# The routing logits of a fused attention and expert kernel as three products of high and low halves, with the order of pieces and all tables of places redrawn

## The chip, the cores and the metric

The kernel runs on one core of a Trainium2 chip. The metric is the device time of one execution in microseconds (us), the median of several. Lower is better. TensorE is called PE (its weight loads PEld), VectorE DVE, ScalarE ACT, GpSimd POOL, and the engine that issues the DMAs SP.

## What is computed

Inputs are `x` and `ctx`, each 32 sequences of 64 tokens of width 128, in fp32. Four stages run one after the other, each added to `x`:

```python
def _L0_xattn_ref(q, k, v):              # decaying running sum of k*v along the sequence, times q
    ...
def _L0_ffn_ref(x, ...):                 # routed experts: 8 experts x 64 slots
    xn = rmsnorm(x, norm_gamma)
    sn = rmsnorm(slot_embeds, slot_norm_gamma)
    logits = jnp.einsum('bnd,esd->bnes', xn, sn)
    dispatch = jax.nn.softmax(logits, axis=1)                          # over the tokens
    combine = jax.nn.softmax(logits.reshape(b, n, e * s), axis=-1)     # over the slots
    slots = jnp.einsum('bnd,bnes->besd', xn, dispatch)
    h = gelu(jnp.einsum('besd,edh->besh', slots, w1) + b1)
    eo = jnp.einsum('besh,ehd->besd', h, w2) + b2
    out = jnp.einsum('bmd,bnm->bnd', eo.reshape(b, e * s, DIM), combine)
    return out
def _L1_xattn_ref(query, key, value, ...):   # 16 heads of 8; a small net on score statistics gives a temperature
    ...
def _L1_ffn_ref(x, ...):                     # layer norm, 128 -> 512, silu, 512 -> 128, weights dequantised
    ...
x = x + _L0_xattn_ref(_layernorm(x), ctx, ctx)
x = x + _L0_ffn_ref(_layernorm(x), ...)
x = x + _L1_xattn_ref(_layernorm(x), ctx, ctx, ...)
x = x + _L1_ffn_ref(_layernorm(x), ...)
```

## The kernel before

The 2048 tokens are worked on in 8 groups of 256 (four sequences, two tiles of 128 tokens). A group passes through five stages: `route` (first attention, norms, logits, both softmaxes and the slots), the experts, `turn` (the combine weights transposed), `attend` (second attention) and `feed` (last feed-forward). The stages are staggered: in iteration `it` the experts work on group `it`, and beside them run `route` of group `it + 1`, `turn` of group `it`, `attend` of group `it - 1` and `feed` of group `it - 2`. Iteration -1 has only the route of group 0 and the preparation of the constants (the prologue). Iterations 8 and 9 have only what is left of `attend` and `feed` (the epilogue). Iterations 2 to 5 are a loop in the program, the others are written out.

Every engine runs its own program in order, and the engines wait for one another by semaphores. The order within an engine is a table written by hand. The expert work of an iteration is cut into 32 pieces, `ORDER`: `("first", n)` is half an expert's first product (two outputs, each by `product`, which is six matmuls of 256 columns), named F0 to F15 below; `("second", p, b)` is a quarter of the second product of a pair of experts, S00 to S33; and after them comes the combining product, OUT. `STEPS_AT` says for each engine and stage ahead of (ACT: behind) which piece each step of that stage stands. A change of the tables changes only who stands behind whom.

In a full iteration PE runs, before the change: V, F0, F1, K, CT, F2, F3, y2T, h3T, r, F4, Q, u, F5, ctxT, F6, S00, S01, scores of tile 0, S02, S03, F7, F8, scores of tile 1, S10 to S13, z, xnT, F9, F10, **LT**, F11, hid1, F12, hid2, **L**, S20, t, S21, S22, S23, PT0, F13, F14, PT1, D, F15, av0, slots, S30, av1, S31, S32, aoT, S33, o, OUT. Here r, ctxT, xnT, LT, L, D and slots belong to the route of the next group, h3T, u and z to `feed`, CT to `turn`, and the others to `attend`.

The two products of the change are both of the normed tokens with the 512 normed slots. LT (line 625) gives the logits with the slots in the partitions, four fp32 matmuls of 256 columns; L (line 631) gives them with the tokens in the partitions, two fp32 matmuls of 512 columns. The trace has two records for each fp32 matmul. DVE takes the maxima of LT and subtracts them (LD, lines 1106 and 1107), ACT takes the exponential (exD, line 869), DVE divides by the sums (DT, lines 1116 to 1118), and PE transposes the result (D, line 639). From L, DVE takes the row maxima (nmC, line 1097) and ACT makes C (line 876). The operand `xnT` comes from PSUM by one ACT copy (line 865), and `snT` by another, once (line 830).

`product` (lines 525 to 529) is already used for the experts' first product: an operand is kept as a high half rounded to the 4-byte type `fp32r` and a low half, which is the rest; three matmuls, high by high, high by low and low by high, are added up in PSUM, and low by low is left out.

In `attend` the small net stands between hid1 and PT0: hid1, hid2 and t are tiny products on PE, h1 and h2 are Gelus on ACT, zt is on DVE (lines 1208 and 1209), inv_t is on ACT (line 921), then DVE scales the scores (Dt, line 1213), ACT takes the exponential (P, line 925) and PE transposes it (PT, line 740). ACT has to load a table whenever it changes between Gelu, Exp and Silu.

## Time and profile before

| | us |
|---|---|
| median of 3 runs | 462.84 (462.35 to 463.53) |
| profiled execution | 462.18, its span 460.2 |
| PE busy in the span | 427.3 (93%) |
| DVE busy | 350.0 (76%) |
| ACT busy | 311.4 (68%) |
| POOL busy | 56.2 (12%) |

A row of the timeline gives the start, the duration, the engine, the line, the operation, output<-input, shapes and the number of instructions merged (x8), and, in brackets, how long the engine had stood idle and whom it waited for. Matmuls are pipelined and their shown ends are modelled, so the cost of a matmul in a stream is read from start to start and not from its duration. A row of a stretch gives its start and end, its length, then the busy time of PE, PEld, DVE, ACT and POOL with the number of instructions, then `PEclk`, the DMA share and GB/s. `PEclk` is the clock that PE was granted, 1.00 for 2.4 GHz and 0.50 for 1.2 GHz.

### The profile page before, as it was taken

To read this page: it belongs to the slowest core of one execution; us is meant where nothing else is said; L and a number is where in the kernel's file an instruction comes from. 1 tells how busy PE (TensorE), PEld (TensorE's weight loads), DVE (VectorE), ACT (ScalarE), POOL (GpSimd) and SP (SyncE) were. 2 spreads that over 40 slices of the span, in tenths; PEclk is the share of its full clock that TensorE was granted. 3 is DMA by queue.
4 is the path that set the end of the run, shared out by engine and by line. 5 is a ranking of instruction groups with operands and counts; after the bars stand their busy time and mean duration, and the time that the engine had idled before them with its cause. 6 is when DMAs were issued, how large, how long until landed. Compare 5 with 4: busy or idle time off the path is not lost.

```text
span 460.2 us, 12158 instructions
## 1 busy us (share of the span) xinstructions
PE 427.3 (93%) x4828; PEld 361.9 (79%) x4828; DVE 350.0 (76%) x878; ACT 311.4 (68%) x589; POOL 56.2 (12%) x100
## 2 busy tenths in 40 slices
PE   6589999999999999999999999999999999897396
PEld 4369888878988797988887898888887898785285
DVE  4848658986988877986898787987898686638662
ACT  3465746894878847893978757883888577742551
POOL 5000003000220023001210022001300040001012
PEclk9869999999999999999999999999999999999699
DMA  3950000000001000100001000100000000000000
GB/s 112 326 163 26 2 1 24 1 2 1 2 1 36 1 1 0 34 0 0 0 0 34 0 0 0 34 0 1 2 2 13 1 3 1 14 1 1 0 1 23
DMA packets 15361, 10.00 MB, mean 22 GB/s; under 512 B 1078, under 2 KB 13920, under 8 KB 15328
## 3 DMA queue, kind: packets, MB, share of 16 engines
q1 hardware_dynamic: 15328, 9.53, 7.0%
q8 instruction: 24, 0.39, 0.4%
q14 instruction: 9, 0.07, 0.1%
HBM read 8.48 MB, written 1.05 MB: 21 GB/s over the span
## 4 chain that ended last, share of the span: by engine, by line
PE 80%; ACT 8%; DVE 6%; SPq 2%; issue 2%; DMA 2%; POOL 0%; ACTq 0%; DVEq 0%; POOLq 0%
PE pair L598 20%; PE hid L527 8%; PE hid L528 6%; PE hid L529 6%; PE mix L746 3%; PE at L706 3%; PE at L740 3%; PE ra L631 3%; PE mix L570 3%; PE at L795 2%; PE at L625 2%; PE mix L807 2%; ACT C L876 2%; PE ra L660 2%; PE hid L651 2%
## 5 line engine op out<-in xcount | busy, mean ns | idle before, releaser
L851 ACT ACTIVATE hT<-hid,vecs 128x256 f32<-128x256 f32 x256 | 103.4, 474 | 67.8 <-PE hid L529 66.9
L598 PEld LDWEIGHTS pair<-w,hT 128*64 128x64 f32 x2048 | 110.7, 137 | 24.7 <-issue 20.0
L598 PE MATMUL pair<-w,hT 128*64 128x128 f32 x2048 | 124.3, 275 | 0.2 <-ACT hT L851 0.2
L527 PE MATMUL hid<-slotsT_hi,w_hi 128*128 128x256 f32 x256 | 82.7, 323 | 3.2 <-DVE slotsT_lo L1131 2.3
L528 PE MATMUL hid<-slotsT_lo,w_hi 128*128 128x256 f32 x256 | 72.7, 284 | 0.0
L529 PE MATMUL hid<-slotsT_hi,w_lo 128*128 128x256 f32 x256 | 72.5, 283 | 0.0
L527 PEld LDWEIGHTS hid<-slotsT_hi,w_hi 128*128 128x128 f32 x256 | 49.1, 192 | 8.7 <-issue 5.4
L528 PEld LDWEIGHTS hid<-slotsT_lo,w_hi 128*128 128x128 f32 x256 | 49.2, 192 | 0.5
L529 PEld LDWEIGHTS hid<-slotsT_hi,w_lo 128*128 128x128 f32 x256 | 49.0, 191 | 0.0
L497 POOL TENSOR_TENSOR f_pow<-f_pow_in,power 128x4 f32<-128x4 f32 x8 | 8.1, 1017 | 257.8 <-DVE f_pow_in L1246 257.8
L1060 DVE TENSOR_TENSOR eo<-pair,b_all 128x512 f32<-128x512 f32 x32 | 21.9, 683 | 14.1 <-PE pair L598 14.1
L1191 DVE TENSOR_REDUCE mx<-at 128x16 f32<-128x1024 f32 x15 | 18.4, 1225 | 16.5 <-PE at L706 16.5
L851 ACT ACT_TABLE_LOAD x22 | 28.2, 1283 | 0.4
L1213 DVE TENSOR_TENSOR Dm<-Dm,inv_t 128x1024 f32<-128x1024 f32 x16 | 18.9, 1222 | 2.9 <-ACT inv_t L921 2.9
L740 PE MATMUL at<-ident,exps 128*128 128x128 f32 x120 | 15.8, 275 | 4.3 <-ACT exps L925 4.3
L1198 DVE TENSOR_REDUCE s<-exps 128x16 f32<-128x1024 f32 x16 | 19.3, 1208 | 0.0
L1196 DVE TENSOR_REDUCE s<-exps 128x16 f32<-128x1024 f32 x16 | 19.3, 1208 | 0.0
L925 ACT ACTIVATE exps<-Dm 128x1024 f32<-128x1024 f32 x16 | 16.9, 1057 | 3.2 <-DVE Dm L1213 2.6
L911 ACT ACTIVATE exps<-Dm 128x1024 f32<-128x1024 f32 x16 | 16.8, 1050 | 3.2 <-DVE Dm L1192 3.1
L1192 DVE TENSOR_TENSOR Dm<-at,mx 128x1024 f32<-128x1024 f32 x15 | 18.4, 1225 | 0.5
L1171 DVE TENSOR_SCALAR KM<-KT,head 128x256 f32<-128x256 f32 x64 | 18.8, 364 | 0.0
L740 PEld LDWEIGHTS at<-ident,exps 128*128 128x128 f32 x120 | 13.2, 140 | 6.0 <-ACT exps L925 3.1
(225 smaller groups left out, 820.4 us busy)
## 6 DMA issues: line engine op xcount, KB each, us to landing
exps<-in_L_ffn_w SPq DMA_DIRECT2D x4, 512.0 KB, 6.3
w<-in_L_ffn_w SPq DMA_DIRECT2D x4, 512.0 KB, 7.5
ctx_in<-in_ctx SPq DMA_DIRECT2D x8, 128.0 KB, 2.2
x_in<-in_x SPq DMA_DIRECT2D x8, 128.0 KB, 2.1
out<-res SPq DMA_DIRECT2D x8, 128.0 KB, 1.8
KM<-in_L_ffn_fc_q SPq DMA_DIRECT2D x2, 256.0 KB, 4.6
KM<-in_L_ffn_fc_scales SPq DMA_DIRECT2D x2, 256.0 KB, 5.0
Dm<-in_L_ffn_slot_embeds SPq DMA_DIRECT2D x1, 256.0 KB, 3.3
```

What stands on the lines that cost most here:

```text
L527: pe.matmul(out, lhsT[0], rhs[0], start=True, stop=False)
L528: pe.matmul(out, lhsT[0], rhs[1], start=False, stop=False)
L529: return pe.matmul(out, lhsT[1], rhs[0], start=False, stop=True)
L598: ins = pe.matmul(pair[64 * k:64 * k + 64, 128 * b:128 * b + 128], hT[:, p, k, c, 64 * b:64 * b + 64], w2[:, 2 * p + k, c, :], start=(c == ...
L740: ins = pe.transpose(tile_banks(g, j)[:, 128 * c:128 * c + 128], P[:, j, 2 * c:2 * c + 2, :], ident[:, :])
L851: ins = act.activation(hT[:, e // 2, e % 2, c, :], hid[half][:, TOK * (c % 2):TOK * (c % 2) + TOK], ACT.Gelu, bias=vecs[:, C_B1 + HC * e + ...
L1060: dve.tensor_tensor(eo[:, p, :, :], pair[:, :].rearrange("p (b d) -> p b d", b=GB), b2_all[:, p, :].unsqueeze(1).to_broadcast([128, GB, D] ...
L1171: ins = dve.tensor_scalar(KM[:, :, h, :], KT[:, :].rearrange("p (b n) -> p b n", b=GB), head8[:, h:h + 1], None, ALU.mult)
L1191: link(dve.tensor_reduce(mx[:, j, :], sc, AX, ALU.max))
L1196: dve.tensor_reduce(s1[:, j, :], e1[:, j, :, :], AX, ALU.add)
L1198: ins = dve.tensor_reduce(s2[:, j, :], e2[:, j, :, :], AX, ALU.add)
L1213: dve.tensor_tensor(Dm[:, j, :, :], Dm[:, j, :, :], inv_t[:, j, :].unsqueeze(2).to_broadcast([128, H, S]), ALU.mult).then_inc(s["Dt_ready" ...
```

## The change

Both LT and L are computed by `product`. For that the operands are split. ACT writes `xnT_hi` and `snT_hi` where it wrote `xnT` and `snT`, and two DVE instructions are new: one for each group, `xnT_lo` (128x256, PSUM minus `xnT_hi`), and one in all, `snT_lo` (128x512). LT and L wait for the low halves. `ORDER` is redrawn: F7 and F8 now stand behind S00, and F9 and F10 around the scores of tile 1. All of `STEPS_AT` is redrawn.

In a full iteration PE now runs: V, F0, F1, K, CT, F2, F3, y2T, r, F4, Q, h3T, F5, F6, S00, u, F7, F8, scores of tile 0, S01, S02, S03, scores of tile 1, F9, ctxT, xnT, F10, S10 to S13, z, **LT**, F11, hid1, F12, hid2, S20, t, **L**, S21, S22, S23, PT0, F13, F14, PT1, av0, D, F15, slots, S30, av1, S31, S32, aoT, S33, o, OUT.

The diff, without the hunk that lists the semaphores' names:

```diff
@@ -64,30 +64,30 @@
 
 FIRSTS = 2 * E
 ORDER = [("first", 0), ("first", 1), ("first", 2), ("first", 3), ("first", 4), ("first", 5), ("first", 6), ("second", 0, 0),
-         ("second", 0, 1), ("second", 0, 2), ("second", 0, 3), ("first", 7), ("first", 8), ("second", 1, 0), ("second", 1, 1), ("second", 1, 2),
-         ("second", 1, 3), ("first", 9), ("first", 10), ("first", 11), ("first", 12), ("second", 2, 0), ("second", 2, 1), ("second", 2, 2),
+         ("first", 7), ("first", 8), ("second", 0, 1), ("second", 0, 2), ("second", 0, 3), ("first", 9), ("first", 10), ("second", 1, 0),
+         ("second", 1, 1), ("second", 1, 2), ("second", 1, 3), ("first", 11), ("first", 12), ("second", 2, 0), ("second", 2, 1), ("second", 2, 2),
          ("second", 2, 3), ("first", 13), ("first", 14), ("first", 15), ("second", 3, 0), ("second", 3, 1), ("second", 3, 2), ("second", 3, 3)]
 PIECES = len(ORDER)
 
 
 
 STEPS_AT = {
-    "pe": {"attend": (0, 2, 4, 5, 9, 13, 20, 21, 22, 25, 27, 28, 29, 31, 32), "feed": (4, 5, 17), "turn": (2,),
-           "route": (4, 6, 17, 19, 21, 27, 28, 28), "later_consts": (3, 26), "first_route": (7, 11, 23, 23, 26, 26, 26, 26),
-           "first_consts": (16, 16), "last_attend": (0, 0, 0, 0, 3, 3, 4, 19, 24, 24, 28, 29, 29, 30, 30),
-           "last_feed": (24, 29, 32)},
-    "dve": {"attend": (0, 0, 0, 3, 6, 6, 9, 13, 14, 15, 18, 18, 21, 23, 26, 31, 32), "feed": (0, 1, 16), "turn": (0,),
-            "route": (0, 4, 5, 8, 11, 16, 17, 17, 17, 19, 21, 21, 30, 30), "later_consts": (3, 15), "split_later": (7, 12),
-            "first_route": (0, 0, 0, 0, 1, 15, 15, 15, 15, 15, 15, 20, 32, 32), "first_consts": (0, 0),
-            "split_first": (24, 26), "last_attend": (0, 0, 1, 6, 6, 6, 6, 8, 8, 24, 24, 24, 27, 30, 31, 32, 32),
-            "last_feed": (26, 28, 32)},
-    "act": {"attend": (1, 2, 4, 13, 13, 19, 21, 23, 24, 24, 24, 29, 31), "feed": (4, 4), "turn": (1,),
-            "route": (0, 4, 15, 22, 22, 23, 23, 26, 29, 30), "later_consts": (13, 13), "split_later": (4, 12),
-            "first_route": (0, 1, 12, 12, 21, 24, 24, 24, 27, 27), "first_consts": (0, 1), "split_first": (16, 23),
-            "last_attend": (0, 0, 0, 0, 5, 17, 17, 27, 30, 30, 30, 30, 32), "last_feed": (31, 32)},
-    "pool": {"attend": (9, 26, 26), "feed": (23,), "turn": (2, 22), "route": (11, 22), "later_consts": (5, 29),
-             "first_route": (0, 14), "first_consts": (0,), "last_attend": (5, 14, 14), "last_feed": (11,)},
-    "sp": {"feed": (10,), "route": (28,), "first_route": (22,), "last_feed": (26,)},
+    "pe": {"attend": (0, 2, 4, 5, 10, 13, 20, 21, 22, 25, 27, 27, 29, 31, 32), "feed": (5, 8, 19), "turn": (2,),
+           "route": (4, 14, 14, 19, 22, 27, 28, 28), "later_consts": (5, 27), "first_route": (0, 0, 8, 8, 8, 22, 25, 26),
+           "first_consts": (0, 0), "last_attend": (0, 2, 9, 9, 9, 9, 9, 9, 15, 15, 21, 21, 21, 32, 32),
+           "last_feed": (18, 30, 32)},
+    "dve": {"attend": (0, 0, 0, 2, 8, 9, 9, 14, 15, 15, 22, 22, 24, 25, 25, 31, 32), "feed": (1, 6, 17), "turn": (0,),
+            "route": (1, 6, 6, 8, 11, 14, 21, 21, 22, 23, 24, 24, 24, 26, 28), "later_consts": (17, 28),
+            "split_later": (8, 11), "first_route": (0, 0, 4, 4, 9, 10, 12, 22, 22, 28, 28, 28, 28, 29, 29),
+            "first_consts": (8, 8, 9), "split_first": (28, 32),
+            "last_attend": (0, 2, 2, 2, 2, 2, 2, 3, 3, 3, 4, 5, 6, 6, 15, 15, 21), "last_feed": (5, 12, 24)},
+    "act": {"attend": (1, 2, 4, 10, 12, 19, 19, 20, 22, 22, 24, 28, 32), "feed": (6, 6), "turn": (1,),
+            "route": (0, 11, 11, 20, 21, 22, 24, 26, 28, 29), "later_consts": (20, 27), "split_later": (4, 6),
+            "first_route": (0, 8, 8, 10, 11, 12, 24, 24, 24, 30), "first_consts": (0, 7), "split_first": (11, 11),
+            "last_attend": (8, 8, 8, 8, 8, 8, 8, 10, 10, 12, 12, 12, 15), "last_feed": (14, 27)},
+    "pool": {"attend": (10, 32, 32), "feed": (13,), "turn": (15, 26), "route": (23, 25), "later_consts": (25, 27),
+             "first_route": (28, 30), "first_consts": (28,), "last_attend": (0, 12, 15), "last_feed": (10,)},
+    "sp": {"feed": (13,), "route": (10,), "first_route": (7,), "last_feed": (32,)},
 }
 
 
...
@@ -180,7 +180,7 @@
         vecs = sb("vecs", NVEC)
         g12 = sb("g12", 1)
         slot_n = sb("slot_n", 4)
-        snT = sb("snT", ES)
+        snT_hi, snT_lo = split("snT", ES)
         w1_hi, w1_lo = split("w1", E, HID)
         w2 = sb("w2", E, HC, D)
         wqT = sb("wqT", D)
...
@@ -215,7 +215,7 @@
         y1 = sb("y1", T, D)
         x1 = sb("x1", T, D)
         xn = sb("xn", T, D)
-        xnT = sb("xnT", TOK)
+        xnT_hi, xnT_lo = split("xnT", TOK)
         nmC = sb("nmC", T)
         C = sb("C", T, ES)
         sumC = sb("sumC", T)
...
@@ -613,22 +613,24 @@
                 pe.wait_ge(s["xn_ready"], nth(g, 1, 1))
                 transposes(ra[0], xn, "xnT_up")
                 yield
-                pe.wait_ge(s["xnT_ready"], nth(g, 1, 1))
+                pe.wait_ge(s["xnT_lo_ready"], nth(g, 1, 1))
                 if not before(g):
-                    pe.wait_ge(s["snT_ready"], 1)
+                    pe.wait_ge(s["snT_lo_ready"], 1)
                 if not isinstance(g, int) or g >= 2:
                     pe.wait_ge(s["Dm1_ready"], nth(g - 2, 1, 1))
                 elif g == 1:
                     pe.wait_ge(s["w_down"], 1)
                 for c in range(EP):
                     slots = slice(128 * c, 128 * c + 128)
-                    ins = pe.matmul(at[c // 2][:, TOK * (c % 2):TOK * (c % 2) + TOK], snT[:, slots], xnT[:, :], start=True, stop=True)
+                    ins = product(at[c // 2][:, TOK * (c % 2):TOK * (c % 2) + TOK], (snT_hi[:, slots], snT_lo[:, slots]),
+                                  (xnT_hi[:, :], xnT_lo[:, :]))
                     if c % 2:
                         ins.then_inc(s["LT_up"], 1)
                 yield
                 pe.wait_ge(s["ctxT_ready"], nth(g, 1, 1))
                 for j in range(T):
-                    pe.matmul(ra[j], xnT[:, 128 * j:128 * j + 128], snT[:, :], start=True, stop=True).then_inc(s["L_up"], 1)
+                    t = slice(128 * j, 128 * j + 128)
+                    product(ra[j], (xnT_hi[:, t], xnT_lo[:, t]), (snT_hi[:, :], snT_lo[:, :])).then_inc(s["L_up"], 1)
                 yield
                 if before(g):
                     pe.wait_ge(s["C_ready"], nth(g, T, T))
...
@@ -827,7 +829,7 @@
                 yield
                 act.wait_ge(s["slotT_up"], 1)
                 act.wait_ge(s["g12_ready"], 1)
-                act.activation(snT[:, :], at[1], ACT.Copy, scale=g12[:, :]).then_inc(s["snT_ready"], 1)
+                act.activation(snT_hi[:, :], at[1], ACT.Copy, scale=g12[:, :]).then_inc(s["snT_hi_ready"], 1)
                 yield
 
             def split_w1(first):
...
@@ -862,7 +864,7 @@
                 act.activation(ctxT[:, :], ra[1][:, 0:TOK], ACT.Copy).then_inc(s["ctxT_ready"], 1)
                 yield
                 act.wait_ge(s["xnT_up"], nth(g, 1, 1))
-                act.activation(xnT[:, :], ra[0][:, 0:TOK], ACT.Copy).then_inc(s["xnT_ready"], 1)
+                act.activation(xnT_hi[:, :], ra[0][:, 0:TOK], ACT.Copy).then_inc(s["xnT_hi_ready"], 1)
                 yield
                 for q in range(2):
                     act.wait_ge(s["LD_ready"], nth(g, 2, q + 1))
...
@@ -971,6 +973,9 @@
                 pre(dve.tensor_copy(vecs[:, :], mix[:, 0:NVEC]))
                 dve.scalar_tensor_tensor(g12[:, :], vecs[:, C_G1:C_G1 + 1], float(D) ** 0.5, vecs[:, C_G2:C_G2 + 1],
                                          ALU.mult, ALU.mult).then_inc(s["g12_ready"], 1)
+                yield
+                dve.wait_ge(s["snT_hi_ready"], 1)
+                dve.scalar_tensor_tensor(snT_lo[:, :], at[1], g12[:, :], snT_hi[:, :], ALU.mult, ALU.subtract).then_inc(s["snT_lo_ready"], 1)
                 yield
 
             def split_w1(first):
...
@@ -1091,6 +1096,9 @@
                 link(dve.scalar_tensor_tensor(r_scale[:, :], r_pow[:, 0:T], float(D) ** 0.5 * 1e12, r_pow[:, T:2 * T], ALU.mult, ALU.min))
                 centred(xn, x1, r_mv, r_scale).then_inc(s["xn_ready"], 1)
                 yield
+                dve.wait_ge(s["xnT_hi_ready"], nth(g, 1, 1))
+                dve.tensor_tensor(xnT_lo[:, :], ra[0][:, 0:TOK], xnT_hi[:, :], ALU.subtract).then_inc(s["xnT_lo_ready"], 1)
+                yield
                 def row_maxima():
                     for j in range(T):
                         dve.wait_ge(s["L_up"], nth(g, T, j + 1))
```

## Rows read from the trace of the kernel before

**Rows 1.** The page: busy time by engine, and the chain that ended last.
```profile
PE 427.3 (93%) x4828; PEld 361.9 (79%) x4828; DVE 350.0 (76%) x878; ACT 311.4 (68%) x589; POOL 56.2 (12%) x100
...
PE 80%; ACT 8%; DVE 6%; SPq 2%; issue 2%; DMA 2%; POOL 0%; ACTq 0%; DVEq 0%; POOLq 0%
```

**Rows 2.** Stretches cut at V: prologue, iterations 0, 1, 3 and 7, epilogue.
```profile
0.00:26.76 26.76, 15.13 (x49) 8.61 (x50) 18.27 (x47) 12.92 (x27) 6.19 (x24) 0.85 0.80 229
26.76:67.42 40.66, 40.22 (x432) 35.73 (x434) 24.43 (x63) 24.68 (x52) 2.05 (x3) 0.93 0.08 27
67.42:115.17 47.75, 46.97 (x574) 39.62 (x572) 40.18 (x100) 33.75 (x66) 4.25 (x8) 1.00 0.03 7
...
166.06:216.94 50.88, 50.35 (x600) 43.23 (x598) 42.17 (x106) 38.00 (x72) 6.50 (x11) 1.00 0.03 8
...
369.59:415.80 46.21, 44.07 (x578) 39.03 (x576) 29.18 (x70) 31.80 (x58) 5.32 (x9) 1.00 0.02 4
415.80:460.20 44.40, 29.24 (x232) 22.80 (x227) 27.12 (x69) 18.20 (x27) 5.89 (x8) 0.88 0.02 7
```

**Rows 3.** PE's timeline of iteration 3: LT, L, PT0 and av0.
```profile
190.96 1.89 PE L625 MATMUL at<-xnT,snT 128*128 128x256 f32 x8
192.50 0.47 PE L527 MATMUL hid<-slotsT_hi,w_hi 128*128 128x256 f32 x1
192.81 0.28 PE L528 MATMUL hid<-slotsT_lo,w_hi 128*128 128x256 f32 x1
192.93 0.28 PE L529 MATMUL hid<-slotsT_hi,w_lo 128*128 128x256 f32 x1
...
195.11 1.98 PE L631 MATMUL ra<-snT,xnT 128*128 128x512 f32 x4
197.03 1.09 PE L598 MATMUL pair<-w,hT 128*64 128x128 f32 x16
197.95 0.26 PE L732 MATMUL mix<-h,m_half 128*64 128x32 f32 x4
...
201.39 1.09 PE L740 MATMUL at<-ident,exps 128*128 128x128 f32 x8 [0.53 <-ACT exps L925]
...
206.44 1.11 PE L746 MATMUL mix<-V,exps 128*64 128x18 f32 x32
```

**Rows 4.** The page's groups: the weight load of one matmul of a product.
```profile
L528 PEld LDWEIGHTS hid<-slotsT_lo,w_hi 128*128 128x128 f32 x256 | 49.2, 192 | 0.5
```

**Rows 5.** ACT's timeline of iteration 3: a Silu step, a table load, inv_t, P.
```profile
175.17 1.57 ACT L938 ACTIVATE uT<-at,vecs 128x256 f32<-128x256 f32 x4
...
196.01 1.28 ACT L869 ACT_TABLE_LOAD   x1
...
198.76 0.23 ACT L921 ACTIVATE inv_t<-zt 128x32 f32<-128x32 f32 x1 [0.30 <-DVE zt L1209]
...
200.28 2.19 ACT L925 ACTIVATE exps<-Dm 128x1024 f32<-128x1024 f32 x2
```

**Rows 6.** DVE's timeline of iteration 3: Dt, DT, x3.
```profile
199.02 2.36 DVE L1213 TENSOR_TENSOR Dm<-Dm,inv_t 128x1024 f32<-128x1024 f32 x2 [0.30 <-ACT inv_t L921]
...
203.46 0.68 DVE L1116 TENSOR_REDUCE sumD<-DT 128x8 f32<-128x512 f32 x1
...
204.41 0.69 DVE L1118 TENSOR_TENSOR DT<-DT,sumD 128x512 f32<-128x512 f32 x1
...
215.25 0.42 DVE L1242 TENSOR_TENSOR x<-x2b,at 128x256 f32<-128x256 f32 x1
```

**Rows 7.** The prologue's timeline: xnT, LT, and the second w1 copy.
```profile
10.26 0.38 ACT L865 ACTIVATE xnT<-ra 128x256 f32<-128x256 f32 x1
...
10.70 1.99 PE L625 MATMUL at<-xnT,snT 128*128 128x256 f32 x8 [0.47 <-ACT xnT L865]
...
17.67 1.06 ACT L836 ACTIVATE w_hi<-exps 128x1024 fp32r<-128x1024 f32 x1 [1.63 <-DMA w<-in_L_ffn_w]
```

**Rows 8.** PE's timeline of iteration 7: the wait ahead of PT0.
```profile
401.92 1.06 PE L740 MATMUL at<-ident,exps 128*128 128x128 f32 x8 [0.93 <-ACT exps L925]
```

More of the change, by code:

```diff
@@ L313, in feed_banks @@
             return (hid[0][:, :], hid[1][:, :], hid[1][:, 0:TOK]) if ended(g) else (at[0], at[1], mix[:, TOK:2 * TOK])
-        names = """vecs_in slots_in mats_in w1_hi_ready w1_lo_ready weights0_in weights1_in weights2_in weights3_in cast_in pool_consts dve_consts pool_pre dve_pre slot_sums slot_norms slots_scaled g12_ready snT_ready
+        names = """vecs_in slots_in mats_in w1_hi_ready w1_lo_ready weights0_in weights1_in weights2_in weights3_in cast_in pool_consts dve_consts pool_pre dve_pre slot_sums slot_norms slots_scaled g12_ready snT_hi_ready snT_lo_ready
             vecs_up w_up w_down slotT_up later_consts
-            x_in_ready ctx_in_ready kv_ready r_up ctxT_up ctxT_ready x1_ready xn_ready xnT_up xnT_ready
+            x_in_ready ctx_in_ready kv_ready r_up ctxT_up ctxT_ready x1_ready xn_ready xnT_up xnT_hi_ready xnT_lo_ready
             L_up nmC_ready C_ready LT_up LD_ready expD_ready DT_ready D_up D_dve D_act
```

## The prediction

> **What bounds the kernel now.** I read the page first, for the engine that carries the span. PE is busy for 93% of it and makes 80% of the chain that ended last [rows 1]. So PE's work counts in full, as long as nothing else holds PE up. Then I cut the span at the start of V into its iterations [rows 2]: the prologue takes 26.76 us, iteration 0 takes 40.66, iteration 1 takes 47.75, iteration 3 takes 50.88 (2, 4, 5 and 6 are within 0.01 of it), iteration 7 takes 46.21 and the epilogue 44.40. In iteration 3 PE is at full clock and busy for 50.35 of 50.88 us. The missing 0.53 is one wait, ahead of PT0, for the exponential P [rows 3]. DVE with 42.17 and ACT with 38.00 have 8.7 and 12.9 us to spare per iteration [rows 2], but they work in order, so a step put at a bad place can still hold PE.
>
> **PE's work, LT and L.** From start to start, a 256-column matmul of a product costs 0.12 us (192.81 to 192.93) [rows 3]. LT before lasts from 190.96 to 0.12 ahead of 192.81, which is 1.73 us. As four products it is 12 x 0.12 = 1.44, so it saves 0.29. L before lasts from 195.11 to 197.03, 1.92 us. After, it is six matmuls of 512 columns, and no row shows one of that type. The upper bound is twice the 256-column one, 0.24. The lower bound comes from LT's fp32: 1.73 / 4 = 0.43 for one matmul whose operand goes through four times, so 0.108 for 256 columns once and 0.217 for 512. That gives 1.30 to 1.44, to which I add 0.1 for the change to the column-halved matmuls behind it, which L before has as well. I take 1.47, nearer the upper end, because LT's own 0.12 is above 0.108. L saves 0.45 and the route 0.74 us of PE's time (bounds 0.67 to 0.81).
>
> The Trainium skill ("TensorE: Matmul & The Clock Gate", "Back-to-back issue gap") gives columns / 2.4 plus 2.5 ns for the gap, 0.109 us at 256 columns and 0.216 at 512. By that, LT is 1.31 and L 1.40, the route saves 0.94, and the forecast would be 1.6 us lower over eight routes. The row of this trace has 0.12 and not 0.109, so I stay with the row.
>
> **The wait ahead of PT0.** It is where the order matters more than the work. I count from the start of LT. Before, t starts at 6.99 (197.95 [rows 3]; L stands ahead of it), PE would reach PT0 at 9.90, and P lets it go at 10.43 (201.39 - 190.96). After, L stands behind t. PE's sum up to PT0 is the same less the saving: 9.90 - 0.74 = 9.16. ACT's chain: F11's matmuls end at 1.44 + 0.72 = 2.16, its Gelus (half of the 1.57 that four such activations take [rows 5]) end near 3.1, h1 near 3.4, h2 after hid2 near 4.4 (I estimate a small activation and the step from engine to engine at 0.3 each, from inv_t's 0.23 and its 0.30 of waiting), F12's Gelus near 5.15, the table load of 1.28 at 6.4, inv_t at 6.7 [rows 5]. t comes at about 4.8, well ahead of that, so the load decides. Half of Dt's 2.36 [rows 6] makes 7.9; P to PT0 takes what it took before, 201.39 - 200.28 = 1.11 [rows 3, 5]: 9.0. C's two exponentials, which stood ahead of P, stand behind it now. So P is there 0.15 us before PE, and the 0.53 goes. The bounds are all of 0.53 and nothing of it.
>
> **What is late next: D.** DVE's order is now Dt, nmC0, nmC1, the PT copy, DT0, DT1. Dt ends near 9.1; the three passes over 512 columns (0.68 each, as one in DT) end at 11.0; DT0 and DT1 take 1.6 each (203.46 to 204.41 + 0.69, [rows 6]), 14.1; the second half of D can start at 14.25. PE has, from 9.16 on, PT0 and PT1 (about 0.9 each from start to start), F13 and F14 (1.44), av0 (1.05, near its shown 1.11 [rows 3]) and the first half of D (0.45): it is there at 13.9. I put a new wait of 0.3 us there (0 to 0.8). Behind it on PE stand F15 and the slots, whose ACT copy Dw is done at about the same time as PE comes. So a full iteration gets shorter by 0.74 + 0.53 - 0.30 = 0.97 us.
>
> **The two new DVE subtractions.** The nearest row is an elementwise pass of 128x256 with an operand in PSUM, 0.42 us [rows 6]. `xnT_lo` adds 0.42 to DVE, which has 8.7 to spare. It stands behind Dm of tile 1, and LT comes only after S10 to S13 and z, over 5 us later; that work hides it. Uncovered it would cost its 0.42 and the latency, 0.5. Moving the scores, h3T, u, ctxT and xnT on PE costs no instruction. Each has its producer at least one piece earlier. On POOL, `acc` now stands ahead of x1b and of the two powers of the route; they are used two pieces later or more, and POOL is busy for 6.5 of 50.88 [rows 2]. On SP the next load stands ahead of the store; both have an iteration.
>
> **Prologue.** Here nothing covers the low halves. xnT was ready and LT started at 10.70 [rows 7]. ACT now writes `snT` before `ctxT`, and `xnT_lo` comes last: xnT's copy moves by ctxT's 0.38 and 0.42 comes behind it, so LT starts about 0.75 later. DVE's maxima follow 0.55 later (the first half of LT is 0.15 shorter). But ACT then waited until 17.67 for a DMA and copied w1 until 18.7 before it could make C [rows 7]. Most of the 0.55 disappears behind that; C starts about 0.25 later, and so does the first piece. One w1 subtraction has moved behind the slots, off this path. I take +0.25 (0 to 1.0, where the upper end has the whole delay and some of PE at half clock: the prologue's mean is 0.85 [rows 2]).
>
> **Iteration 0** has PE busy for 40.22 of 40.66 [rows 2]: -0.74 of work, about -0.1 of idle: -0.8. **Iteration 1** idles 0.78 and has the same steps less `feed`: -0.95. **Iteration 7** has no route, so no saving. It waits 0.93 ahead of PT0 [rows 8], F12's Gelu now stands between h2 and the table load, and no L covers it: +0.3. The epilogue's order per engine differs in one place (h3T behind the second PT copy on DVE, under PE's av work): 0.
>
> **Sum.** +0.25 - 0.8 - 0.95 - 5 x 0.97 + 0.3 = -6.05 us. On the profiled execution this makes its span 460.2 into 454.2, and with the 1.98 us around it 456.1. The median of the runs is 0.66 above the profiled execution, so the time is 462.84 - 6.05 = 456.8.
>
> **Rivals.**
>
> *Partly given back.* PE's saving holds, but the wait ahead of PT0 stays, or D's becomes 0.8. Then a full iteration gains about 0.45, iteration 0 and 1 as much: -6.05 + 5 x 0.52 + 0.5 + 0.35 = -2.6, 460.2 us. For it: my margin at PT0 is 0.15 us out of a chain of nine steps. Against it: both chains are made of rows whose spread is small.
>
> *All given back.* A steady iteration becomes bound by the loop through ACT and DVE, and PE only waits more: within 1.4 us of 462.8. For it: three chains (S0, PT0, D) come within 0.5 us of PE. Against it: 8.7 and 12.9 us of spare time.
>
> *Slower, by the scores of tile 0.* They overwrite the banks that ACT reads for Silu, so PE waits for u_ready. Before, four pieces and more lay between; now only F7 and F8. From the start of u: F6's Gelus end at about 0, the table load at 1.3, the Silus (1.57 [rows 5]) at 2.85; PE comes at 1.73 + 1.44 + 0.1 = 3.25. The margin is 0.4 us. If ACT is later than that by more than the gain of 0.97, so over 1.4 us late in each iteration, the kernel gets slower; at 2.4 us late it is +1.0 in each of iterations 1 to 6, and the other terms are -0.25: 468.6.
>
> *Slower, by weight loads.* The change has 18 loads for a route where the trace before has 12, and a load is shown with 192 ns [rows 4]. Were they not hidden, LT would be 12 x 0.31 = 3.7 and L 6 x 0.41 = 2.5, together 2.6 more than before, times eight: some 483 us. Against it: the experts' products have the same loads and start every 0.12 us [rows 3]. The Trainium skill (same page, "LDWEIGHTS (loading the stationary operand)") has a load cost its columns / 1.2, 107 ns for 128, whatever the rest; laid end to end with the matmuls it would speak for this rival, and with 107 beside 107 under one another the trace's 0.12 agrees better.
>
> **How the numbers follow.** The measurement tells about 0.3%, 1.4 us, from no change. My forecast (454.2 to 459.0) gets 0.60; partly given back (to 461.4) 0.22; all given back 0.10; slower by the scores' wait, or another wait like it, 0.06; by weight loads 0.02. Faster 0.82, same 0.10, slower 0.08. The range must leave out no more than 0.2. Its low end has the route at 0.81 seven times, D's wait at 0 six times and the prologue at 0: -6.05 - 0.5 - 1.8 - 0.25 = -8.6, 454.2. Its high end takes in most of the partly given back case: 460.6.
>
> **What would show it.** LT from start to start 1.44, L near 1.4; no wait at L740 in iterations 2 to 6, and one of about 0.3 at L639 for DT; DVE's new line 0.4 us and no PE wait at LT for it; iterations of 49.9 us; iteration 7 no shorter; first piece at 27.0. It would be wrong if PE waits at the scores (L706) for Silu, or if iterations stay above 50.4.

## The result and the profile after

Over 14 runs of each kernel on the same chip the time went from 463.45 us (462.04 to 464.96) to 460.46 us (458.42 to 462.50). The ratio is 0.9943, with a 95% interval from 0.9928 to 0.9958. The change makes the kernel faster by 0.57%, some 3 us. The forecast was 6.05 us less. So the direction came true, and the size came to just under half.

The profiled execution of the kernel after took 460.53 us (span 458.6), which is its median. The one of the kernel before took 462.18 (span 460.2) and is 1.3 us below the 463.45 that 14 runs gave. A comparison of the two traces thus understates the gain by 1.3 us.

The page after, engines and chain (before: [rows 1]):

```profile
PE 426.1 (93%) x4876; PEld 364.2 (79%) x4876; DVE 356.2 (78%) x887; ACT 311.2 (68%) x589; POOL 57.3 (12%) x100
...
PE 84%; DVE 7%; ACT 2%; SPq 2%; DMA 2%; issue 2%; POOL 1%; ACTq 0%; POOLq 0%; DVEq 0%
```

PE has 48 more matmuls and is busy for 1.2 us less. ACT's share of the chain fell from 8% to 2%: the wait for P in the full iterations went. The stretches, cut at each start of V: prologue, iterations 0, 1, 3, 6 and 7, epilogue. The columns are those of [rows 2].

```profile
0.00:27.05 27.05, 14.25 (x56) 9.22 (x56) 18.28 (x48) 12.83 (x27) 5.26 (x21) 0.87 0.79 227
27.05:66.78 39.73, 39.30 (x437) 35.05 (x439) 26.01 (x66) 24.34 (x52) 3.01 (x6) 0.96 0.09 28
66.78:113.87 47.09, 46.51 (x581) 40.04 (x578) 40.38 (x101) 33.89 (x66) 4.08 (x8) 1.00 0.03 7
...
164.03:214.18 50.15, 50.08 (x607) 43.41 (x605) 42.83 (x107) 37.98 (x72) 6.74 (x11) 1.00 0.03 8
...
314.50:364.78 50.28, 50.22 (x606) 43.49 (x604) 42.74 (x107) 37.98 (x72) 6.71 (x11) 1.00 0.02 5
364.78:411.71 46.93, 43.65 (x567) 38.70 (x565) 30.31 (x69) 32.03 (x58) 5.03 (x9) 1.00 0.02 5
411.71:455.88 44.17, 31.83 (x240) 23.98 (x236) 26.77 (x69) 18.20 (x27) 6.20 (x8) 0.85 0.01 3
```

In iteration 3 PE idles 0.07 us in place of 0.53. The cut before the epilogue in [rows 2] was 0.32 us too late: the last V starts at 415.48 in the trace of before, and the last `res` starts at 457.59. With that mended, and the epilogue taken to the start of the last `res` in both, the stretches compare as follows.

| stretch | before | after | difference | forecast |
| --- | --- | --- | --- | --- |
| prologue | 26.76 | 27.05 | +0.29 | +0.25 |
| iteration 0 | 40.66 | 39.73 | -0.93 | -0.80 |
| iteration 1 | 47.75 | 47.09 | -0.66 | -0.95 |
| iterations 2 to 6, sum | 254.42 | 250.91 | -3.51 | -4.85 |
| iteration 7 | 45.89 | 46.93 | +1.04 | +0.30 |
| epilogue | 42.11 | 44.17 | +2.06 | 0 |
| sum | 457.59 | 455.88 | -1.71 | -6.05 |

PE's timeline of iteration 3 after, with LT, L, PT0, av0 and D (before: [rows 3]):

```profile
189.04 0.36 PE L527 MATMUL at<-xnT_hi,snT_hi 128*128 128x256 f32 x1
...
190.52 0.28 PE L527 MATMUL hid<-slotsT_hi,w_hi 128*128 128x256 f32 x1
...
193.93 0.50 PE L527 MATMUL ra<-snT_hi,xnT_hi 128*128 128x512 f32 x1
194.26 0.39 PE L528 MATMUL ra<-snT_lo,xnT_hi 128*128 128x512 f32 x1
194.49 0.40 PE L529 MATMUL ra<-snT_hi,xnT_lo 128*128 128x512 f32 x1
...
195.52 2.84 PE L598 MATMUL pair<-w,hT 128*64 128x128 f32 x48
198.29 1.09 PE L742 MATMUL at<-ident,exps 128*128 128x128 f32 x8
...
201.61 1.11 PE L748 MATMUL mix<-V,exps 128*64 128x18 f32 x32
202.66 1.28 PE L641 MATMUL ra<-ident,DT 128*128 128x128 f32 x8
203.69 0.36 PE L527 MATMUL hid<-slotsT_hi,w_hi 128*128 128x256 f32 x1
```

LT takes 1.48 us from start to start and L 1.59. A matmul of 512 columns starts 0.23 us after the one ahead of it. No row of PE's matmuls has a wait in brackets, neither at PT0 (L742) nor at D (L641). The row of D's weight loads has one, for the second half of DT:

```profile
203.28 0.42 PEld L641 LDWEIGHTS ra<-ident,DT 128*128 128x128 f32 x4 [0.21 <-DVE DT L1126]
```

ACT's and DVE's timelines show the chain to P and DVE's new subtraction:

```profile
194.09 1.28 ACT L923 ACT_TABLE_LOAD   x1
...
196.90 1.06 ACT L927 ACTIVATE exps<-Dm 128x1024 f32<-128x1024 f32 x1 [0.25 <-DVE Dm L1221]
```

```profile
184.07 0.41 DVE L1100 TENSOR_TENSOR xnT_lo<-ra,xnT_hi 128x256 fp32r<-128x256 f32 x1
...
195.64 2.36 DVE L1221 TENSOR_TENSOR Dm<-Dm,inv_t 128x1024 f32<-128x1024 f32 x2 [1.13 <-ACT inv_t L923]
...
202.53 0.69 DVE L1126 TENSOR_TENSOR DT<-DT,sumD 128x512 f32<-128x512 f32 x1
```

P starts 196.90 - 189.04 = 7.86 us after LT, so PT0 could have gone at 7.86 + 1.11 = 8.97 (forecast 9.0). PE comes at 9.25 (forecast 9.16). DVE has the second half of DT at 203.22, 14.18 after LT (forecast 14.1), and PE comes there at about 14.1 rather than 13.9, so little of the 0.30 at D is left. D takes 1.03 from start to start and took 0.94, but that wait was there before as well, with 0.18 at the weight loads in place of 0.21. It grew by 0.03; most of the 0.09 lies at D's first matmul, behind av0, where the next one starts after 0.16 in place of 0.10.

In iteration 1 PE has a wait that iterations 2 to 6 lack, ahead of hid1 (L721). It stands as `issue` in the row, but hid1 waits for the statistics of the scores, and DVE ends their last step at 90.72 + 0.18 = 90.90:

```profile
91.00 0.31 PE L721 MATMUL mix<-mean_rows,m_row 128*64 128x32 f32 x4 [0.52 <-issue]
```

```profile
90.72 0.18 DVE L1213 TENSOR_SCALAR var<-var 128x32 f32<-128x32 f32 x1
```

Iteration 7, PE's four waits (before it was 0.93 ahead of PT0 [rows 8], and 0.25, 0.35 and 0.55 at other places):

```profile
374.25 1.99 PE L797 MATMUL at<-h3T,fc 128*128 128x256 f32 x8 [0.21 <-DVE h3T L1264]
...
391.15 0.31 PE L721 MATMUL mix<-mean_rows,m_row 128*64 128x32 f32 x4 [0.68 <-DVE res L1269]
397.93 1.06 PE L742 MATMUL at<-ident,exps 128*128 128x128 f32 x8 [1.46 <-ACT exps L927]
404.17 1.09 PE L598 MATMUL pair<-w,hT 128*64 128x128 f32 x16 [0.93 <-ACT hT L853]
```

The prologue (before: [rows 7]): LT starts at 11.29, 0.59 us later than before, behind `xnT_lo`, and ACT's second w1 copy stands behind its DMA until 18.27, 0.60 us later than before.

```profile
11.29 0.39 PE L527 MATMUL at<-xnT_hi,snT_hi 128*128 128x256 f32 x1 [1.24 <-DVE xnT_lo L1100]
```

```profile
18.27 1.06 ACT L838 ACTIVATE w_hi<-exps 128x1024 fp32r<-128x1024 f32 x1 [1.62 <-DMA w<-in_L_ffn_w]
```

The epilogue has no new wait. What differs is PE's clock. The scores of tile 0, eight matmuls, and the four idle ones ahead of them, in the timeline of before and then of after:

```profile
420.23 1.03 PE L534 MATMUL pair<-ident 128*128 128x256 f32 x4
421.19 1.09 PE L706 MATMUL at<-KM,QT 64*64 64x512 f32 x8
...
435.58 4.21 PE L534 MATMUL pair<-ident 128*128 128x256 f32 x12
```

```profile
416.46 1.55 PE L534 MATMUL pair<-ident 128*128 128x256 f32 x4
417.94 1.98 PE L708 MATMUL at<-KM,QT 64*64 64x512 f32 x8
...
433.23 4.85 PE L534 MATMUL pair<-ident 128*128 128x256 f32 x12
```

The same matmuls take 1.98 us in place of 1.09. Before, the granted clock is at half (1.2 GHz) from 12.6 to 22.9 us after V, once. After, it is at half twice, from 5.1 to 8.6 and from 15.3 to 25.6 us after V. In the second stretch the idle matmuls end 4.7 us after they start, at 437.9, which is where PT0 starts. From PT0 to the last `res` both epilogues take 17.96 us (439.63 to 457.59 and 437.92 to 455.88), so the 2.06 us lie ahead of it.

### The profile page after: what moved, and what is told of

Read it like the earlier page. It is cut to its first block, busy times and chain, and to the rows that moved or that the text cites. A ratio compares the mean times of both kernels' runs of the same rounds, so it can differ in the third digit from the quotient of the medians.

```text
span 458.6 us, 12258 instructions
## 1 busy us (share of the span) xinstructions
PE 426.1 (93%) x4876; PEld 364.2 (79%) x4876; DVE 356.2 (78%) x887; ACT 311.2 (68%) x589; POOL 57.3 (12%) x100
## 4 chain that ended last, share of the span: by engine, by line
PE 84%; DVE 7%; ACT 2%; SPq 2%; DMA 2%; issue 2%; POOL 1%; ACTq 0%; POOLq 0%; DVEq 0%
PE pair L598 24%; PE hid L527 7%; PE hid L528 6%; PE hid L529 6%; PE at L708 4%; PE mix L748 3%; PE at L742 3%; PE at L797 3%; PE mix L570 2%; PE mix L809 2%; PE pair L534 2%; PE ra L641 2%; DMA w<-in_L_ffn_w 2%; PE ra L653 2%; PE ra L662 2%
## 5 line engine op out<-in xcount | busy, mean ns | idle before, releaser
L527 PE MATMUL hid<-slotsT_hi,w_hi 128*128 128x256 f32 x256 | 80.9, 316 | 2.3 <-DVE slotsT_lo L1139 2.3
L1179 DVE TENSOR_SCALAR KM<-KT,head 128x256 f32<-128x256 f32 x64 | 22.4, 420 | 0.0
L742 PE MATMUL at<-ident,exps 128*128 128x128 f32 x120 | 15.9, 275 | 1.5 <-ACT exps L927 1.5
L708 PE MATMUL at<-KM,QT 64*64 64x512 f32 x120 | 17.2, 645 | 0.0
```

The lines of the kernel that those rows point to most:

```text
L527: pe.matmul(out, lhsT[0], rhs[0], start=True, stop=False)
L708: ins = pe.matmul(tile_banks(g, j)[64 * par:64 * par + 64, 512 * half:512 * half + 512], QT[r, 64 * b:64 * b + 64], KM[r, b, :, :], start= ...
L742: ins = pe.transpose(tile_banks(g, j)[:, 128 * c:128 * c + 128], P[:, j, 2 * c:2 * c + 2, :], ident[:, :])
L1179: ins = dve.tensor_scalar(KM[:, :, h, :], KT[:, :].rearrange("p (b n) -> p b n", b=GB), head8[:, h:h + 1], None, ALU.mult)
```

## The experiments

The two theories to be told apart on the steady part were these. **Theory 1:** the products' saving reaches the end only because the new order takes away the wait ahead of PT0 and hides `xnT_lo`. **Theory 2:** the order itself has a price, and past some point less work on PE turns into waits. The rival was that the products give their 0.74 us whatever the order. For iteration 7 and the epilogue: the new places cost there, against a granted clock that falls at other places from execution to execution.

### The products on the old places

```diff
-ORDER, STEPS_AT of the kernel after
+ORDER, STEPS_AT of the kernel before, with a place for each new step:
+    "dve": "route": (0, 4, 5, 8, 11, 16, 16, 17, ...), "first_route": (0, 0, 0, 0, 1, 2, 15, ...), "first_consts": (0, 0, 1)
```

> The products alone, on the order and places of before; the only additions to the tables are the new DVE steps (snT_lo behind vecs, xnT_lo in the prologue behind xn, in an iteration behind res and ahead of LD). Theory 1 (the redrawn order is what makes room for the low half): xnT_hi comes after s0 has begun, so on DVE xnT_lo stands behind s1, var and res, ends about 0.4 us after them and some 1.8 us after PE wants LT. A full iteration is then 50.88 - 0.6 (work) + 1 to 1.9 (wait at LT) = 51.3 to 52.2, the kernel 466 to 472 us. Theory 2 (the products give the gain whatever the order): the wait is covered, an iteration is 50.3, the kernel about 459.

Measured: 472.40 us, 1.0205 times the kernel before (1.0168 to 1.0242). A full iteration takes 52.17 us. The stretch of iteration 3, and the two waits in it:

```profile
169.88:222.05 52.17, 49.97 (x606) 43.53 (x604) 42.61 (x107) 38.03 (x72) 6.52 (x11) 1.00 0.03 8
```

```profile
196.62 0.39 PE L527 MATMUL at<-xnT_hi,snT_hi 128*128 128x256 f32 x1 [1.67 <-DVE xnT_lo L1100]
...
206.50 1.09 PE L742 MATMUL at<-ident,exps 128*128 128x128 f32 x8 [0.53 <-ACT exps L927]
```

PE's busy time falls by 0.38, and 1.67 us of waiting for `xnT_lo` is added. On the old places, with `xnT_lo` behind `res`, the products make the kernel 2% slower. The rival falls.

### The order alone

```diff
-product(at[c // 2][...], (snT_hi, snT_lo), (xnT_hi, xnT_lo))   # and the same for L
+pe.matmul(at[c // 2][...], snT[:, slots], xnT[:, :], start=True, stop=True)
 # ORDER and STEPS_AT of the kernel after, without the places of the new steps
```

> The redrawn order and places alone, with both products in fp32 and without the low halves. Theory 1 (the work saved counts, 0.58 us in a full iteration as the trace after shows, LT 1.73 to 1.48 and L 1.92 to 1.59; the order alone gives the wait of 0.53 and takes new waits and switches of about 0.4): an iteration is 50.15 + 0.58 = 50.7, the kernel within 1.5 us of before, 462 to 465. Theory 2 (the order gives the gain, the work does not matter): an iteration stays at 50.15 to 50.3, the kernel 459 to 461.

Measured: 463.96 us, ratio 1.0032 (1.0013 to 1.0050). A full iteration takes 50.79:

```profile
165.08:215.88 50.80, 50.74 (x601) 43.17 (x599) 42.49 (x106) 38.12 (x72) 6.75 (x11) 1.00 0.03 8
```

No wait is left, and the 0.53 ahead of PT0 is gone. Yet the iteration is only 0.09 shorter, because PE's busy time rose from 50.35 to 50.74 with the same matmuls. So the order costs 0.44 us per iteration by itself. Start to start, u's matmuls take 1.64 in place of 1.54, PT's 1.82 for 1.73, D 1.04 for 0.94, the turn of `ctx` 0.21 for 0.14, and the experts' first products in sum 0.20 more; the turn of `h` takes 0.08 less and the second products 0.05 less. Three of these pieces now stand beside one of another shape: u behind S00, PT1 ahead of av0, and D behind av0. But by PE's rows the number of changes of shape (whole array, half its columns, half its rows, a quarter) rises only from 21 to 23 in the iteration. At 0.1 each that is about 0.2 of the 0.44. The other rows, such as `ctx`, have new neighbours without a new change of shape, and why they take longer stays open. From here to the kernel after the products give 50.79 - 50.15 = 0.64.

Iteration 1 behaves in another way. It takes 47.12 us with the order alone and 47.09 in the kernel after, so there the products give 0.03.

### Only the high halves

```diff
-product(ra[j], (xnT_hi[:, t], xnT_lo[:, t]), (snT_hi[:, :], snT_lo[:, :])).then_inc(...)
+pe.matmul(ra[j], xnT_hi[:, t], snT_hi[:, :], start=True, stop=True).then_inc(...)   # LT alike
```

This leaves out of LT and L the two products that have a low half.

> The kernel after, with LT and L as high by high alone: the eight and four matmuls with a low half are left out, so the logits are coarser; the low halves are still made and still waited for. PE's work falls by 8 x 0.118 + 4 x 0.233 = 1.9 us in each iteration. Theory 1 (PE is the bound, its work counts in full): a full iteration is 48.3, the kernel about 447 to 448. Theory 2 (PE then runs ahead of ACT's chain, since only LT's share lies ahead of t and L's behind it): the wait ahead of PT0 or D comes back with 0.7 to 1.0, an iteration is 49.0 to 49.3, the kernel 452 to 455.

Measured: 453.88 us, ratio 0.9800 (0.9761 to 0.9839); 49.18 per full iteration. PE's waits there:

```profile
188.88 0.31 PE L720 MATMUL mix<-mean_rows,m_row 128*64 128x32 f32 x4 [0.17 <-DVE res L1268]
...
195.58 1.09 PE L741 MATMUL at<-ident,exps 128*128 128x128 f32 x8 [0.59 <-ACT exps L926]
```

Eight matmuls of 0.117 and four of 0.233 are gone, 1.87 us, and the iteration gets 0.97 shorter. Of the rest, 0.59 is a wait for P and 0.17 one for `res`. The kernel after stands near the edge: with less of PE's work the exponentials come last.

### Iteration 7 in its old order

```diff
+ORDER_7, STEPS_AT_7 = those of the kernel before
+# build() takes them where it == GROUPS - 1
```

> The kernel after, but iteration 7 (the last with experts, without a route) runs with the order and places of before. Theory 1 (iteration 7 got longer by its order: 45.89 to 46.93): it goes back to about 45.9 and the kernel gains 1.0, if the epilogue does not change. Theory 2 (the end of the kernel is set by where PE's clock falls, not by that order): the stretch from the start of iteration 7 to the end changes by something else than 1.0, since the epilogue moves by over 1 us the other way.

Measured: 459.12 us, ratio 0.9924 (0.9895 to 0.9953). Iteration 7 and the epilogue:

```profile
364.58:410.48 45.90, 43.76 (x566) 38.72 (x564) 29.06 (x69) 31.84 (x58) 5.01 (x9) 1.00 0.02 4
```

```profile
410.48:454.19 43.71, 31.16 (x240) 24.27 (x236) 26.78 (x69) 18.23 (x27) 6.21 (x8) 0.88 0.01 4
```

Iteration 7 takes 45.90 again, all of its 1.03 back. The new order is right for an iteration with a route and wrong for the one without. By the runs alone 0.9924 can't be told from the 0.9943 of the kernel after; the two stretches carry the reading. In this execution the clock falls only once, from 15.9 to 26.1 us after V, and the epilogue still takes 43.71.

### L back ahead of t

```diff
-"route": (4, 14, 14, 19, 22, 27, 28, 28)    # pe
+"route": (4, 14, 14, 19, 21, 27, 28, 28)
```

> The kernel after with one step moved on PE: L stands ahead of S20 and so ahead of t, as before. Theory 1 (the wait ahead of PT0 went because t now comes ahead of L): t, zt and inv_t come 1.6 us later, of which 0.9 is covered since inv_t waited for its table load anyway, and 0.3 since P was that much ahead of PE; a wait of about 0.45 us comes back ahead of PT0, a full iteration is 50.6, the kernel 463. Theory 2 (it went because C now stands behind P on ACT): no wait comes back, an iteration stays at 50.15, the kernel at 460.5.

Measured: 463.03 us, ratio 0.9995 (0.9978 to 1.0012); 50.75 per full iteration and 47.75 in iteration 1.

```profile
199.71 1.09 PE L742 MATMUL at<-ident,exps 128*128 128x128 f32 x8 [0.53 <-ACT exps L927]
```

One place in the table, and the whole 0.53 us is back. The iteration is 0.60 longer, 0.13 short of the one before, and the runs show no gain any more. It is the only step of the order that was moved by itself. The epilogue, whose code this edit doesn't touch, took 42.09 us here with the clock at half from 12.6 to 22.9 us after V, as in the kernel before, whose epilogue took 42.11. With the clock at the same place the two orders take the same. And in the kernel of old places above the old order took 43.98, with the clock at half twice. The length goes with where the clock falls in that execution.

### The clock in the epilogue, after and before

```diff
+if last(g):
+    keep_clock(3, pair)          # ahead of the wait for y2
 ...
 if last(g):
-    keep_clock(6, pair)          # ahead of hid1
+    keep_clock(20, pair)
```

> The kernel after with idle matmuls on PE in the epilogue: 3 more ahead of the wait for y2, and 20 in place of 6 ahead of the wait for the statistics, so that PE hardly stands still there. Theory 1 (the epilogue got 2.1 us longer in the profiled execution since PE's clock was at half in other places, 3 us of it around the scores): the granted clock stays at 1.00 through the epilogue, from V to the last res it takes 41 to 41.5 us where it took 44.2, the kernel is at 457 to 458, and the executions lie closer together than 4 us. Theory 2 (the epilogue is longer by its redrawn order): the clock is full but it still takes over 43 us, the kernel stays within 1 us of 460.5.

> The kernel before with the same idle matmuls in its epilogue. Theory 1: from V to the last res it takes 41 to 41.5 us where the profiled execution took 42.1, and as much as in the kernel after with them; the median of its executions falls by 1 to 2.5 us, to 461 to 462.5. Theory 2 (the order of the epilogue matters): 41 or less here while the kernel after with them stays 1 to 2 us above.

Measured, on the kernel after: 458.19 us, ratio to the kernel before 0.9915 (0.9886 to 0.9943). On the kernel before: 461.57, ratio 0.9958 (0.9933 to 0.9982). The epilogue of the first, at full clock throughout:

```profile
411.43:452.61 41.18, 35.18 (x274) 28.03 (x270) 26.78 (x68) 18.21 (x27) 6.21 (x8) 1.00 0.01 4
```

It takes 41.18 us, 2.99 less than after; the second takes 41.86, with the clock at half for some 3 us of it. Over the runs the idle matmuls give about 1.3 us after (0.9943 - 0.9915) and 1.9 before. The 1.3 is not clear of noise, as the two intervals overlap; the 1.9 is.

### LT or L back in fp32

```diff
-product(ra[j], (xnT_hi[:, t], xnT_lo[:, t]), (snT_hi[:, :], snT_lo[:, :])).then_inc(...)
+pe.matmul(ra[j], xnT_hi[:, t].bitcast(fp32), snT_hi[:, :].bitcast(fp32), ...).then_inc(...)
```

Both take the high halves as their fp32 operands, so the low half is missing from that product; the second kernel does the same with LT alone.

> The kernel after, with L alone back as two fp32 matmuls, of the high halves read as fp32 (the low halves are left out of L). It sizes L's term. Theory 1 (L as a product saves 0.33 us of PE's time, as its start-to-start times say, 1.92 to 1.59): a full iteration is 50.15 + 0.33 = 50.48. Theory 2 (the forecast's 0.45 is right and is lost elsewhere): 50.60.

> The kernel after, with LT alone back as four fp32 matmuls, of the high halves read as fp32 (the low halves are left out of LT). It sizes LT's term. Theory 1 (LT as a product saves 0.25 to 0.29): a full iteration is 50.40 to 50.44. With the run before the two sizes add up to the 0.64 by which the iteration of the order alone (50.79) was longer than that of the kernel after. Rival: LT stands ahead of t, so more than its own time comes back, as a wait ahead of PT0: 50.6 or more.

Measured: L in fp32 462.92 us, ratio 1.0005 (0.9979 to 1.0030); LT in fp32 461.89, ratio 0.9982 (0.9954 to 1.0009). The stretch of iteration 3 in each:

```profile
164.83:215.30 50.47, 50.40 (x605) 43.05 (x602) 42.83 (x107) 38.10 (x72) 6.75 (x11) 1.00 0.03 8
```

```profile
164.80:215.28 50.48, 50.42 (x602) 43.53 (x600) 42.83 (x107) 37.98 (x72) 6.75 (x11) 1.00 0.03 8
```

L from the first of these, in its timeline:

```profile
194.73 1.98 PE L633 MATMUL ra<-snT_hi,xnT_hi 128*128 128x512 f32 x4
196.65 0.55 PE L598 MATMUL pair<-w,hT 128*64 128x128 f32 x6
```

L in fp32 takes 1.92 against 1.59, and the iteration 0.32 more. LT in fp32 adds 0.33. The sum of 0.65 agrees with the 0.64 from the order-alone kernel. In iteration 1, though, the kernel with LT in fp32 takes 47.09, as much as the kernel after: LT's saving is worth nothing there. L's is, with 47.40 when L is in fp32.

### All that helped, together

```diff
+ORDER_7, STEPS_AT_7 and the epilogue's idle matmuls as above
+if not before(g):
+    keep_clock((4, 3)[q], hid[0])    # prologue, ahead of each half of D
+if not before(g):
+    keep_clock(5, hid[0])            # prologue, ahead of the slots
```

> The kernel after, with iteration 7 in the order of before, the idle matmuls in the epilogue, and idle matmuls in the prologue as well (4 and 3 ahead of the two halves of D, 5 ahead of the slots). Theory 1 (each place costs what the profiles show, on its own): -1.0 for iteration 7, -2.5 for the epilogue, and in the prologue the slots' products at full clock, 1.8 us less, and the first pieces as well: the sum is 460.5 - 1.0 - 2.5 - 1.8 = 455, 1.8% under before. Rival: the prologue is bound by the DMA of w1 and by ACT and gives nothing: 457.

> The kernel with all three repairs (iteration 7 as before, idle matmuls in the epilogue and the prologue) with 4 in place of 5 idle matmuls ahead of the slots in the prologue, and 22 in place of 20 ahead of the wait for the statistics. PE was busy with the fifth for 0.5 us when the slots' operand was ready, and the clock still fell for some 3 us in one profiled epilogue. Expected: 0.4 us less in the prologue, 0 to 0.8 in the epilogue, so 453.5 to 454.3 against 454.5. Rival: PE then stands still for longer and loses its clock once more in some executions: 455 or more.

Measured: 454.46 us (454.25 to 456.64), ratio 0.9819 (0.9792 to 0.9847). With 4 in place of 5 ahead of the slots and 22 in place of 20 ahead of hid1: 454.75 (454.13 to 455.45), ratio 0.9821 (0.9797 to 0.9845). The prologue and the epilogue of the latter:

```profile
0.00:26.94 26.94, 18.72 (x77) 13.55 (x78) 18.29 (x48) 13.09 (x27) 5.29 (x21) 1.00 0.78 226
408.90:450.08 41.18, 36.04 (x278) 28.78 (x274) 26.78 (x68) 18.21 (x27) 6.21 (x8) 1.00 0.01 4
```

The clock is full throughout, iteration 0 takes 38.16 in place of 39.73, iteration 7 45.90, the epilogue 41.18. Both kernels beat both the one before (by 1.8%) and the one after (by 1.2%). Between the two the runs show no difference. These shares are read from one execution each; the profiled execution of the first kernel, with 456.64, was its slowest.

## Why the direction was right and the size wrong

In the full iterations the mechanism held. L behind t frees PT0 (shown by moving L back, which brings the 0.53 back), `xnT_lo` is hidden by its new place (shown by the old places, where it costs 1.67), the scores of tile 0 don't wait for the Silus, and the extra weight loads are hidden, since the matmuls start every 0.12 us. The chain to P ended within 0.1 us of the forecast, and PE reached PT0 within 0.1.

The prologue, +0.29 for +0.25, agrees by luck. C was to start 0.25 later and started 0.59 later (19.23 for 18.64), behind the DMA that came 0.60 later. With unchanged prologue code that copy of w1 started at 17.74 to 18.32 in other executions, and the second half of the slots had the clock back and made up the difference. Iteration 0, -0.93 for -0.80, is no proof either: its mean granted clock was 0.96 and before 0.93, so that some of the 0.93 us is the clock's, how much stays open. The last two kernels, which differ in a single idle matmul there, took 28.21 and 26.94 us for the prologue.

Of the 6.05 us that were forecast some 3.05 are missing. They lie at four terms: 1.34 in the full iterations, 0.29 in iteration 1, 0.74 in iteration 7 and about 0.8 in the epilogue; the prologue and iteration 0 together give 0.09 back.

- **The full iteration, 0.73 us and not 0.97.** The forecast was 0.74 + 0.53 - 0.30. Measured is 0.64 + 0.53 - 0.44. Of the work, L was over-sized: 0.45 forecast, 0.32 to 0.33 measured. Its six matmuls are 6 x 0.233 = 1.40 as bounded, but I counted one change of shape with 0.1, and there are two, one on either side, 0.19 together. LT gives 0.33 for 0.29. The order's own cost was sized as one new wait of 0.30 at D and came as something else: D's wait grew by 0.03, and PE's busy time for the same matmuls rose by 0.39, which shows as no wait. About half of it fits two more changes of shape at 0.1 us; what makes the rest stays open. I had written that moving the steps "costs no instruction" and took that for no cost. Over five iterations the miss is 1.34 us.
- **Iteration 7, +1.04 and not +0.30.** I named the right cause, F12's Gelu between h2 and the table load, at the right place, and looked at that place alone. P's wait grew by 0.53, `res` by 0.33, the second products behind av0 wait 0.93 for hT, where 0.55 stood before, and 0.21 for `h3T` is new; 0.25 for an earlier hT went. The old order in this iteration takes all of it back. The 0.21 comes from DVE and POOL in each other's way (the last section).
- **Iteration 1, -0.66 and not -0.95.** Here the step that failed is that `xnT_lo` costs nothing, since DVE "has 8.7 to spare" and later work hides it. From the scores of tile 0 to the statistics DVE works without a gap, and `xnT_lo` stands in that chain. The statistics then come last, and PE waits 0.52 for them ahead of hid1. Without the low half (order alone) hid1 starts 23.94 us after V, with it 24.22. So LT's saving is lost there, and the other wait, for P, is gone as forecast. In iteration 3 the same statistics are done at 190.04 and hid1 starts at 191.32.
- **The epilogue, 0 forecast, +2.06 between the traces.** Of this 1.3 us is that the profiled execution of before was shorter than its median; if its other stretches are as stable as they were in the experiments, that lay in its epilogue. It leaves about 0.8 us, and with it the stretches add up to the runs: -1.71 - 1.3 = -3.0, against 463.45 - 460.46 = 2.99. The order itself costs nothing that the traces show: with the clock at half over the same stretch the new order took 42.09 and the old one 42.11. The same order took 42.09 to 44.17 us in seven kernels, the old one 42.11 and 43.98 in two, and at full clock the new one takes 41.18. The forecast put at 0 what the clock can do to this stretch; that the executions of after lose more by it than those of before is worked out from the medians, and why stays open.

The Trainium skill ("TensorE: Matmul & The Clock Gate", "Back-to-back issue gap") gave 0.216 us for 512 columns and 0.109 for 256. The rows have 0.233 and 0.117, 7 to 8% more, so what I had worked out from that page, 0.94 for the route, would have been further off than 0.74; the measured 0.64 decides. The same page ("The HAM clock gate") says that the monitor runs free of the kernel's start, so that the point at which the clock changes differs from run to run. The epilogues here agree: with the epilogue's code unchanged the clock first fell at 5.1, 12.6 or 15.9 us after V (the kernel after, L ahead of t, iteration 7 in its old order).

The rival "partly given back", 460.2 us, is where the time landed, but not by its own mechanism: the wait ahead of PT0 did not stay, and D's did not grow. The result of "all given back" came only where part of the change was taken back, as with L ahead of t. "Slower" by waits is what the products do without the new places.

## What to carry to other kernels

A new form of matmul is priced with both of its edges, and an order with what its pieces cost beside their new neighbours, since that hides in busy time: compare PE's busy time of an unchanged set of matmuls, not only its waits. Spare time of an engine over a whole iteration says nothing of a step that stands in a chain without a gap: look at that chain in each written-out iteration as well. A table of places tuned for the steady loop should be tried apart in the written-out last iteration, where it cost 1.0 us of the 4.2 that the change had won in iterations 1 to 6. Where PE idles in a prologue or an epilogue, idle matmuls that keep its clock can be worth as much as the change that was studied: here 1.3 to 1.9 us in the epilogue and, between two single executions, some 1.6 in iteration 0.

## What the runs showed that I had not expected

Where a step is moved beside another engine's, both can slow down with no wait. DVE's eight `KM` copies (tensor_scalar, 128x256) took 2.32 us in iteration 3 of before and 2.81 after, and also 2.81 with the order alone. They now run beside POOL's `acc`, x1b and r_pow, and x1b's copy takes 0.53 there, where it took 0.40. It costs nothing in iteration 3, as DVE has 7 us to spare:

```profile
169.93 2.81 DVE L1179 TENSOR_SCALAR KM<-KT,head 128x256 f32<-128x256 f32 x8
```

```profile
171.01 0.53 POOL L478 COPY x1b<-x 128x256 f32<-128x256 f32 x1
```

In iteration 7 it does cost something. The same eight copies take 3.97 us in the kernel after, where POOL works beside them through six steps, and `h3T` behind them comes 0.21 us late for PE. In the kernel with LT in fp32, whose code is the same there, they take 2.18, POOL's first `acc` takes 2.63 in place of 0.78, and iteration 7 takes 46.63 in place of 46.93. So one engine or the other loses. The copies start 0.16 us ahead of `acc` in both executions, so what decides which one it is stays open. The copies in iteration 7, after and with LT in fp32:

```profile
369.78 3.97 DVE L1179 TENSOR_SCALAR KM<-KT,head 128x256 f32<-128x256 f32 x8
```

```profile
371.82 2.18 DVE L1179 TENSOR_SCALAR KM<-KT,head 128x256 f32<-128x256 f32 x8
```

And a median of three, 462.84, with a profiled execution of 462.18, stood for a kernel whose 14 runs have their median at 463.45: a tenth of a per cent of luck, a fifth of the effect.
